# Attention row maxima split before a single bf16 transpose, and more places for q/k parts and y

**Trace summary.** The page is one execution under the profiler, slowest core; times in us unless marked ns, Lnnn a source line. Parts: engine busy times, 40 slices in busy tenths (PEclk is TensorE's granted clock), DMA queues, the critical chain, the costliest instruction groups (busy, mean ns, idle before and its releaser), DMA issues.

```text
span 2260.4 us, 60487 instructions
## 1 busy us (share of the span) xinstructions
PE 2031.3 (90%) x16562; PEld 1439.2 (64%) x16562; DVE 1679.5 (74%) x5864; ACT 1359.5 (60%) x2625; POOL 1326.8 (59%) x2187
## 2 busy tenths in 40 slices
PE   2789998999989999999989999999999999999986
PEld 2446666666666666666667666666666666666655
DVE  5578787877777787777777778777777778777751
ACT  0356665666666566666656666565666656666663
POOL 2246665556666565665656666565566655566553
PEclk6799999999999999999999999999999999999998
DMA  3233333223333223333322333332233332233310
GB/s 94 71 92 93 93 106 95 82 72 99 84 104 102 79 79 89 92 95 104 97 73 77 91 93 106 100 90 74 83 93 94 106 93 83 68 92 94 94 40 27
DMA packets 196073, 197.22 MB, mean 87 GB/s; under 512 B 49818, under 2 KB 170778, under 8 KB 195610
## 3 DMA queue, kind: packets, MB, share of 16 engines
q1 hardware_dynamic: 177236, 174.24, 26.9%
q0 software_dynamic: 6144, 16.79, 2.8%
q10 hardware_dynamic: 12288, 1.60, 0.4%
HBM read 37.85 MB, written 17.83 MB: 25 GB/s over the span
## 4 chain that ended last, share of the span: by engine, by line
PE 73%; DVE 6%; issue 6%; DMA 5%; SPq 3%; ACT 3%; ACTq 3%; POOL 1%; DVEq 0%; POOLq 0%
PE pv_bank L867 12%; PE st_bank L826 11%; PE ffn_bank L935 11%; PE acc_bank L955 10%; PE s_bank L849 10%; PE front_bank L884 6%; PE front_bank L894 4%; PE acc_bank L908 3%; ACTq L493 2%; DMA q_aug<-parts 2%; SPq L312 2%; PE ffn_bank L908 2%; PE front_bank L875 2%; DMA q_aug<-m_parts 2%; DVE s_bank L583 1%
## 5 line engine op out<-in xcount | busy, mean ns | idle before, releaser
L583 DVE CUSTOM_DVE_ANT_0 s_bank<-s_bank,mask 128x512 f32<-128x512 f32 (+3 forms) x2048 | 964.2, 510 | 240.3 <-PE s_bank L849 237.0
L505 ACT ACTIVATE prob<-st_bank 128x512 f32<-128x512 f32 x1280 | 737.0, 598 | 478.5 <-PE st_bank L826 323.6
L415 POOL TENSOR_SCALAR_AFFINE_SELECT prob<-prob 128x256 f32<-128x256 f32 (+1 forms) x1280 | 463.4, 371 | 637.1 <-ACT prob L505 629.6
L849 PE MATMUL s_bank<-k_aug,q_aug 102*128 102x512 bf16 (+3 forms) x2048 | 498.2, 305 | 69.9 <-DVE row_max L583 67.3
L826 PE MATMUL st_bank<-q_aug,k_aug 112*128 112x128 bf16 (+3 forms) x3584 | 512.1, 248 | 52.2 <-issue 22.0
L826 PEld LDWEIGHTS st_bank<-q_aug,k_aug 112*128 112x128 bf16 (+1 forms) x3584 | 243.2, 99 | 257.9 <-ACT prob L505 109.7
L428 POOL TENSOR_TENSOR h_lo<-h_full,h_hi 128x512 fp32r<-128x512 f32 x256 | 328.2, 1282 | 124.6 <-ACT h_hi L561 121.7
L867 PE MATMUL pv_bank<-prob,v_aug 128*32 128x512 f32 (+3 forms) x4096 | 358.4, 445 | 0.2 <-POOL prob L415 0.2
L935 PE MATMUL ffn_bank<-x2T_hi,w1T 128*128 128x256 f32 x1024 | 286.4, 312 | 37.8 <-ACT h_full L557 18.9
L583 DVE DVE_READ_ACCUMULATOR2_ANT row_max<- 128x1 f32 x2048 | 283.4, 138 | 0.7
L849 PEld LDWEIGHTS s_bank<-k_aug,q_aug 102*128 102x128 bf16 x2048 | 184.0, 99 | 130.4 <-DVE row_max L583 94.5
(11 more groups left out here) (111 smaller groups left out, 2928.9 us busy)
## 6 DMA issues: line engine op xcount, KB each, us to landing
q_aug<-parts SPq DMA_DIRECT2D x384, 128.0 KB, 2.4
k_aug<-parts SPq DMA_DIRECT2D x384, 128.0 KB, 2.5
res<-emb SPq DMA_DIRECT2D x32, 512.0 KB, 4.7
yT<-y_raw SPq DMA_DIRECT2D x128, 128.0 KB
inv_denom<-inv_scratch SPq DMA_DIRECT2D x64, 256.0 KB
out<-res SPq DMA_DIRECT2D x32, 512.0 KB, 3.0
q_aug<-m_parts ACTq DMA_DIRECT2D x384, 4.0 KB, 1.8
emb<-table,ids POOLq DMA_INDIRECT x128
```

Source lines behind the costliest of these rows:

```text
L415: pool.affine_select(out=v, in_=v, compare_op=ALU.is_ge, fill=0.0, base=0, pattern=pat, channel_multiplier=-1).then_inc(zero_done, 1)
L505: act.activation(prob[:, m, :], st_bank[n % 2][:], ACT.Exp).then_inc(exp_done, 1)
L583: ins = dve.tensor_tensor_reduce(bank_cols, bank_cols, mask[:, T - w:T], 1.0, MASKED, ALU.add, ALU.max, row_max[:, g % 2, GH * h + qb:GH * ...
L849: ins = pe.matmul(s_bank[n % 2][:, col:col + w], q_aug[0:K_SCORES, bp, GH * g + h, qb * P:qb * P + P], k_aug[0:K_SCORES, bp, GH * g + h, 0 ...
```

**Timings so far.**

| | before |
|---|---|
| median of three runs | 2267.3 us (2263.5 to 2271.9) |
| profiled execution, time | 2262.15 us |
| profiled execution, span | 2260.4 us |
| TensorE busy | 2031.3 us (90%) |
| VectorE busy | 1679.5 us (74%) |
| ScalarE busy | 1359.5 us (60%) |
| GpSimd busy | 1326.8 us (59%) |
| mean granted TensorE clock | 0.962 of full speed |

**Computes.**

```python
h = take(weight, x)                                  # 32 x 512 ids, 256 channels, f32
h = h + attn(layernorm(h), W_attn, W_proj)           # causal, ALiBi bias, softmax over keys
h = h + ffn(layernorm(h), W1, b1, W2, b2)            # ternary weights, 1024 hidden, relu
...
scores = einsum('bhqd,bhkd->bhqk', q, k) * scale + slopes * (k_pos - q_pos)   # -inf above the diagonal
att = softmax(scores, axis=-1)
y = einsum('bhqk,bhkd->bhqd', att, v)
```

**Modification.** The row maxima of a group, 16 columns on 128 partitions, are split by VectorE into three bf16 columns sets before the transpose, two slots ahead of it. One bf16 matmul against a bf16 identity transposes all 48 columns. ScalarE copies the 48 rows out of the bank one slot later, and one DMA on its queue writes all three rows of `q_aug`. The transpose of group 0 moves from slot 34 to slot 35. The parts of q/k get four places where they had two, and `y_raw` two where it had one. The scratch for dynamic DMAs is set to 8192.

```diff
-MAX_SLOT = {5: 1, 15: 2, 25: 3, 34: 4}
+MAX_SLOT = {5: 1, 15: 2, 25: 3, 35: 4}
+SPLIT_LAG = -2
...
-        parts = sb("parts", [P, 2, 3, T], BF16)
+        parts = sb("parts", [P, 4, 3, T], BF16)
...
-        y_raw = sb("y_raw", [P, T], F32)
+        y_raw = sb("y_raw", [P, 2, T], F32)
...
-        m_parts = sb("m_parts", [16, 3, P], BF16)
-        m_rest = sb("m_rest", [16, P], F32)
+        m_cols = sb("m_cols", [P, 3, 16], BF16)
+        m_rest = sb("m_rest", [P, 16], F32)
+        m_parts = sb("m_parts", [48, P], BF16)
+        ident16 = sb("ident16", [P, P], BF16)
...
+            def max_rows(b, g):
+
+                act.wait_ge(m_mm, upto(b, 4, g + 1))
+                wait(act, m_in[(g - 1) % 4], 16, b if g else b - 1, 16)
+                act.copy(m_parts[:], max_bank(g)[0:48, 0:P]).then_inc(m_ev, 1)
+
             def max_out(b, par, g):
-
-                wait_alone(act, m_step, 16, b, 4 * g + 4)
+                wait_alone(act, m_ev, 4, b, g + 1)
                 wait_alone(act, st_mm, 40, b - 2, 40)
-                for k in range(3):
-                    dst = q_aug[MAX_ROW + k:MAX_ROW + k + 1, par, GH * g:GH * g + GH, :]
-                    act.dma_start(dst.rearrange("p h t -> p (h t)"), m_parts[:, k, :]).then_inc(m_in[g], 16)
+                dst = q_aug[MAX_ROW:MAX_ROW + 3, par, GH * g:GH * g + GH, :]
+                act.dma_start(dst.rearrange("p h t -> p (h t)"), m_parts[:]).then_inc(m_in[g], 16)
...
-                        wait(act, aug_in[(n - 2) % 4], 96, b if n >= 2 else b - 1, 96)
-                        split_high(parts[:, n % 2, 0, :], front_bank[:], qk_mm, qk_hi, 4, b, n)
+                        wait(act, aug_in[n], 96, b - 1, 96)
+                        split_high(parts[:, n, 0, :], front_bank[:], qk_mm, qk_hi, 4, b, n)
...
-                            wait(act, y_in[(g - 1) % 4], 32, b if g else b - 1, 32)
-                            act.copy(y_raw[:], pv_bank[:]).then_inc(y_ev, 1)
+                            wait(act, y_in[(g - 2) % 4], 32, b if g >= 2 else b - 1, 32)
+                            act.copy(y_raw[:, g % 2, :], pv_bank[:]).then_inc(y_ev, 1)
...
-                    if slot - 1 in MAX_SLOT:
-                        g = MAX_SLOT[slot - 1]
+                    if slot - SPLIT_LAG in MAX_SLOT:
+                        g = MAX_SLOT[slot - SPLIT_LAG]
...
-                            pe.wait_ge(s_max, upto(mb, 40, UNITS * g + UNITS))
-                            pe.transpose(max_bank(g)[0:16, 0:P], row_max[:, g % 2, :], ident[:]).then_inc(m_mm, 1)
+                            pe.wait_ge(m_step, upto(mb, 16, 4 * g + 4))
+                            pe.matmul(max_bank(g)[0:48, 0:P], m_cols[:].rearrange("p k c -> p (k c)"), ident16[:],
+                                      start=True, stop=True).then_inc(m_mm, 1)
...
-    nc = bacc.Bacc("TRN2", target_bir_lowering=False, num_devices=1)
+    nc = bacc.Bacc("TRN2", target_bir_lowering=False, num_devices=1, dynamic_dma_scratch_size=8192)
```

More of the change, by code:

```diff
@@ L255, in block_program @@
         s_mm, s_max = sem("s_mm"), sem("s_max")
-        m_mm, m_step = sem("m_mm"), sem("m_step")
+        m_step, m_mm, m_ev = sem("m_step"), sem("m_mm"), sem("m_ev")
         m_in = [sem(f"m_in{g}") for g in range(GROUPS)]
@@ L311, in spread @@
                     dst = aug[ALIBI_ROWS + k:ALIBI_ROWS + PART_ROWS:TERMS, par, h0:h0 + 8, :]
-                    sp.dma_start(dst.rearrange("p h t -> p (h t)"), parts[:, n % 2, part, :]).then_inc(aug_in[n], 16)
+                    sp.dma_start(dst.rearrange("p h t -> p (h t)"), parts[:, n, part, :]).then_inc(aug_in[n], 16)
             def iteration(t, par):
@@ L338, in iteration @@
                             rows = slice(64 * (g % 2), 64 * (g % 2) + 64)
-                            sp.dma_start(yT[rows, g // 2, :], y_raw[0:127:2, :]).then_inc(y_in[g], 16)
-                            sp.dma_start(denom[16 * g:16 * g + 16, :], y_raw[1:128:32, :]).then_inc(y_in[g], 16)
+                            sp.dma_start(yT[rows, g // 2, :], y_raw[0:127:2, g % 2, :]).then_inc(y_in[g], 16)
+                            sp.dma_start(denom[16 * g:16 * g + 16, :], y_raw[1:128:32, g % 2, :]).then_inc(y_in[g], 16)
                     if slot in INV_OUT_SLOT:
@@ L386, in _ @@
             pool.memset(neg_half[:], -0.5).then_inc(const_ok, 1)
-            pool.wait_ge(const_ok, 4)
+            pool.memset(ident16[:], 0.0).then_inc(const_ok, 1)
+            pool.wait_ge(const_ok, 5)
+            pool.affine_select(out=ident16[:], in_=ident16[:], compare_op=ALU.not_equal, fill=1.0, base=0,
+                               pattern=[[-1, P]], channel_multiplier=1).then_inc(const_ok, 1)
             pool.affine_select(out=ident[:], in_=ident[:], compare_op=ALU.not_equal, fill=1.0, base=0,
@@ L419, in qk_low @@
                 pool.wait_ge(qk_mid, upto(b, 4, n + 1))
-                wait(pool, aug_in[(n - 2) % 4], 96, b if n >= 2 else b - 1, 96)
-                pool.tensor_tensor(parts[:, n % 2, 2, :], qk_rest[:], parts[:, n % 2, 1, :],
+                wait(pool, aug_in[n], 96, b - 1, 96)
+                pool.tensor_tensor(parts[:, n, 2, :], qk_rest[:], parts[:, n, 1, :],
                                    ALU.subtract).then_inc(qk_lo, 1)
@@ L511, in iteration @@
                     b = t + 1
+                    if slot - 1 in MAX_SLOT:
+                        g = MAX_SLOT[slot - 1]
+                        mb = t if g < 4 else t + 1
+                        if present(mb):
+                            max_rows(mb, g % 4)
                     if slot - 2 in MAX_SLOT:
@@ L527, in iteration @@
                         act.wait_ge(qk_r, upto(b, 4, n + 1))
-                        act.copy(parts[:, n % 2, 1, :], qk_rest[:]).then_inc(qk_mid, 1)
+                        act.copy(parts[:, n, 1, :], qk_rest[:]).then_inc(qk_mid, 1)
                     if slot in V_SLOT and present(b):
@@ L576, in max_unit @@
                 if m == 0:
-                    wait(dve, m_mm, 4, b if g >= 2 else b - 1, (g - 2) % 4 + 1)
+                    wait(dve, m_step, 16, b if g >= 2 else b - 1, 4 * ((g - 2) % 4) + 2)
                 wait_alone(dve, s_mm, 40, b, n + 1)
@@ L607, in max_split @@
             def max_split(b, g):
-                dve.wait_ge(m_mm, upto(b, 4, g + 1))
                 if g:
-                    dve.wait_ge(m_in[g - 1], upto(b, 48, 48))
+                    dve.wait_ge(m_mm, upto(b, 4, g))
                 else:
-                    wait(dve, m_in[3], 48, b - 1, 48)
-                src = max_bank(g)[0:16, 0:P]
-                dve.tensor_scalar(m_parts[:, 0, :], src, -1.0, None, ALU.mult).then_inc(m_step, 1)
+                    wait(dve, m_mm, 4, b - 1, 4)
+                dve.wait_ge(s_max, upto(b, 40, UNITS * g + UNITS))
+                src = row_max[:, g % 2, :]
+                dve.tensor_scalar(m_cols[:, 0, :], src, -1.0, None, ALU.mult).then_inc(m_step, 1)
                 dve.wait_ge(m_step, upto(b, 16, 4 * g + 1))
-                dve.scalar_tensor_tensor(out=m_rest[:], in0=src, scalar=-1.0, in1=m_parts[:, 0, :],
+                dve.scalar_tensor_tensor(out=m_rest[:], in0=src, scalar=-1.0, in1=m_cols[:, 0, :],
                                          op0=ALU.mult, op1=ALU.subtract).then_inc(m_step, 1)
                 dve.wait_ge(m_step, upto(b, 16, 4 * g + 2))
-                dve.tensor_copy(m_parts[:, 1, :], m_rest[:]).then_inc(m_step, 1)
+                dve.tensor_copy(m_cols[:, 1, :], m_rest[:]).then_inc(m_step, 1)
                 dve.wait_ge(m_step, upto(b, 16, 4 * g + 3))
-                dve.tensor_tensor(m_parts[:, 2, :], m_rest[:], m_parts[:, 1, :], ALU.subtract).then_inc(m_step, 1)
+                dve.tensor_tensor(m_cols[:, 2, :], m_rest[:], m_cols[:, 1, :], ALU.subtract).then_inc(m_step, 1)
             def y_reciprocal(b, c):
@@ L642, in iteration @@
                         wait(dve, qk_lo, 4, b, n) if n else wait(dve, qk_lo, 4, b - 1, 4)
-                        dve.tensor_tensor(qk_rest[:], front_bank[:], parts[:, n % 2, 0, :],
+                        dve.tensor_tensor(qk_rest[:], front_bank[:], parts[:, n, 0, :],
                                           ALU.subtract).then_inc(qk_r, 1)
@@ L690, in iteration @@
                         statistics(emb[:, par], 0, (2 * n, 2 * n + 1), t + 2, 4 * n)
-            dve.wait_ge(const_ok, 6)
+            dve.wait_ge(const_ok, 8)
             steps = [0]
@@ L776, in _ @@
             chunk(3, [raw_proj[:, i, P * c:P * c + P] for c in range(CC) for i in range(2)])
-            pe.wait_ge(const_ok, 6)
+            pe.wait_ge(const_ok, 8)
             pe.wait_ge(w_step, W_SUMMED)
@@ L809, in front_bank_free @@
                 else:
-                    pe.wait_ge(m_step, upto(b, 16, 4 * (n % 4) + 2))
+                    pe.wait_ge(m_ev, upto(b, 4, n % 4 + 1))
             def st_unit(b, par, n):
@@ L815, in st_unit @@
                 if m == 0:
-                    pe.wait_ge(m_in[g], upto(b, 48, 48))
+                    pe.wait_ge(m_in[g], upto(b, 16, 16))
```

(4 more changed lines are left out.)

**Outcome.** Slower: a run takes 5.4% more time than it did.

The changed kernel takes 2386.7 us (median of four runs, 2383.0 to 2398.9) beside 2269.1 us for the kernel before on the same chip: a ratio of 1.0537 (95% interval 1.0511 to 1.0562). It is slower by about 118 us.

A forecast was written before the change was run, and what follows sets the result against it. TensorE was taken to bound the steady stretch, so only its idle time could be won: 16 + 15 + about 30 = 61 us, less some 6, gives 55; 2267 - 55 = 2212 us, range 2165 to 2258.

The forecast's parts named there:

- the four split steps on the narrow 128x16 tile: VectorE's split ahead of the transpose: 0.4 us for four steps, 0.9 us saved per group, 3.7 us a sequence.
- about 30 of TensorE's 67.3 us of waits for the maxima: TensorE's waits for VectorE's maxima, late when ScalarE and VectorE are held up: about 30 of 67.3 us go.
- TensorE's work stays the same: On TensorE, one transpose replaces one transpose, so its own work stays.
- ScalarE's side: ScalarE drops two sends (1.22 us), gains a 0.3 us copy, saves 3.7 us a sequence; its 41.2 us parts wait goes.
- a slower end through the copy: ScalarE's copy between transpose and send lands maxima later: 0.3 us per group, 2305 us at most, 2290 likelier; slower 0.06.
- 15 of the 22 us of TensorE's idle time called issue: Idle time before the transposed-score matmuls, taken as the same wait for row maxima to land: 15 of 22.0 us won.
- The size of the gain, 55 us: On TensorE, 16 + 15 + about 30 = 61 us won, less some 6 us returning: 55 us.
- 6 us for what comes back as waits: Some 6 of the 61 us return as waits on ScalarE, which TensorE then meets sooner.

**Why the prediction was wrong.**

The prediction was 2212 us, a gain of 55; the kernel took 2387 us, a loss of 118. The main cause is that the four VectorE steps that split the row maxima into bf16 parts now read SBUF alone and are held while GpSimd works: they are recorded as running but don't get on. The fourth group of heads (group 3) loses most, 3.8 us a sequence, since its split falls in the slot (23 of 40) where GpSimd also makes a bias addition. With those four steps replaced by reductions with one input each and all the rest of the change kept, the kernel took 2236.3 us, 0.9912 of the kernel before, and no step took over 0.173 us. With only GpSimd's two bias additions moved to other slots the changed kernel took 2247.8 us (0.9975), while the same move did nothing for the kernel before (1.0006).

Point by point:

- **That the four split steps on the narrow 128x16 tile take 0.4 us, 0.9 us less than before: wrong, and the step that failed.** Unheld they take about 0.7 us; with the holds they take 2.06 us on average (264 us over 128 groups), more than the 1.33 us before. The estimate went by the size of the tile and not by where the operands lie. The sign stood in the trace of before. Its two steps that read PSUM took 245 to 279 ns in all instances; half of them, in the tile view of m_parts:

```profile
L615 DVE TENSOR_SCALAR m_parts<-acc_bank x64: 245/274/279, 100.3 to 2175.4; 16x128 bf16<-16x128 f32 x64
L617 DVE SCALAR_TENSOR_TENSOR m_rest<-acc_bank,m_parts x64: 278/279/279, 100.6 to 2175.7; 16x128 f32<-16x128 f32 x64
```

  The two that read SBUF alone took 214 to 1244 and 278 to 1990 ns. With only GpSimd's two additions moved in the kernel before, these became 214 to 2174 and 278 to 400 ns, and the two that read PSUM stayed at 245 to 281. The change took all four steps to SBUF, and in group 3 to the stretch where GpSimd works longest without a pause.
- **That about 30 of TensorE's 67.3 us of waits for the maxima go: wrong as it came out, near without the hold.** They rose to 122.4 us; with the four steps replaced by reductions they fell to 30.4 us.
- **That TensorE's work stays the same: missed.** The matmuls are as many, but they took 2091.3 us at a mean granted clock of 0.945, where they took 2031.3 us at 0.962 in the kernel before and 2041.1 us at 0.966 with the four steps replaced by reductions. Behind one wait of 3.62 us the granted clock was 0.54 over 6 us. So the loss is not waiting alone: 60 of the 126 us between the spans before and after are longer work.
- **ScalarE's side: right.** One send of 0.74 us and one copy of 0.25 us stand in for three sends of 0.61 us; the maxima land in time (TensorE's outright waits for them fell from 16.3 to 2.3 us), and the wait for a place in the parts is gone. The forecast of a slower end through the copy has no support in the trace.
- **That 15 of the 22 us of TensorE's idle time called issue are the same wait: wrong.** They stayed, at 24.3 us without holds and 24.9 with them. In the trace of before there are 13 of them, about 133 us apart (884.24, 1017.57, 1150.82 us): one at each further turn of the loop over two sequences, and not one at the head of each group.
- **The size of the gain, 55 us: too large even without the hold.** With the four steps replaced by reductions the kernel gained 20 us (0.9912 of 2254). Besides those 15 us, TensorE met a wait that hardly showed before: 39.9 us for the parts of q/k to land, where it was 1.1 us. It comes to that wait earlier, in the median 36.5 us behind a sequence's first transposed-score matmul instead of 39.2, while the sends of these parts are issued at the same 33.2 to 33.3 us. The forecast had set 6 us for what comes back as waits. Of the 20 us, about 10 are what the four places for the parts of q/k and the two for y bring when they are put alone into the kernel before (2245.3 us, 0.9957).

On the mechanism, the runs show that the hold depends on the kind of step and on GpSimd's work: among the split's steps, 512 reductions took 0.16 to 0.17 us each, the steps that read PSUM 0.25 to 0.28 us, and holds came only on the scalings, casts and subtractions that read SBUF alone. The Trainium skill, page "SBUF — State Buffer", section "Who interferes with whom", says that VectorE and GpSimd share one pair of SBUF ports, that copies, casts and scalings from SBUF to SBUF can want it, as do instructions with two SBUF inputs against a GpSimd instruction that reads SBUF, and that reductions on trn2 never do. The traces agree in each kind, by the numbers just given. That the port is what is held is the explanation of the Trainium skill; no run here shows the port itself.

The longest hold, 5.44 us for a step of 16 columns, did not end when the GpSimd instruction running at its start finished; the step stayed behind nine more. The same page of the Trainium skill, section "Summary: rules for kernel authors", says that the second to issue "fully blocks until the first finishes". Here the measurement goes further.

**What to carry to other kernels.**

Before an operation is moved from PSUM to SBUF on VectorE, look at what GpSimd does at that place, and read minimum, median and maximum of VectorE's SBUF-only instructions: a spread like 214 to 1244 ns on a tile of fixed size pointed here to a hold, not to work. A small step can be held through a long run of GpSimd instructions (5.44 us for 16 columns here), so place it after a pause of GpSimd, move GpSimd's movable work away, or use a kind of instruction that wasn't held (here the reductions). And look twice at what TensorE loses when it stands still for some microseconds: as idle time (66 us here), and as longer work at a lower granted clock (60 us here).

**What was not expected of the hardware.**

A VectorE step over 16 columns was held for 5.44 us, through the GpSimd instruction running at its start and nine more in a row, and ended as GpSimd fell idle. In other sequences the same step was let in between two GpSimd instructions: after 2.0 to 2.2 us nine times in 32, and, with GpSimd's bias additions moved, at the end of the first one with another right behind (1.04 us, after GpSimd had paused). What decides at which boundary it is let in isn't settled by these traces. Group 3's four steps fell from 4.47 to 1.59 us a sequence when 2.8 us of GpSimd work (two additions of two instructions, 1.4 us each) were moved, and the 5.4% loss went with it.
